# Residual projection and its statistics computed in node attention, whole turns in edge attention, node operands in PSUM

## The edit

In edge attention the sixteen records of four-column products per chunk become eight turns of all 128 columns, into one bank for the denominator and one for the maximum; ScalarE picks every 32nd column in two copies. The product with `res_W` and its statistics leave node relations; node attention loads `x3` again, turns it, multiplies and keeps the statistics. Some operands of VectorE move from SBUF to PSUM in node mean, node mlp, node relations and node attention. In node mlp a product with a table of nodes that have edges stands in place of a comparison. In node relations the turn of packed rows and its copy come later in the order of a step.

```diff
@@ node_mean
+            dve.tensor_copy(ps_rdeg[:, 0:K * NCH], S["rdeg"][:, :]).then_inc(s_rdeg, 1)
+            dve.wait_ge(s_rdeg, 1)
...
-                                  columns(S["rdeg"], c).unsqueeze(2).to_broadcast([P, K, F]),
+                                  columns(ps_rdeg, c).unsqueeze(2).to_broadcast([P, K, F]),
@@ node_mlp
-                    pe.wait_ge(s_up, c - 1)
+                    pe.wait_ge(s_most, c - 1)
...
-                dve.tensor_tensor(four(up[:, u % 2, :]), four(ps_a[u % 2][:, :]), part(u, 1), ALU.subtract).then_inc(s_up, 1)
+                dve.tensor_tensor(four(ps_a[u % 2][:, :]), four(ps_a[u % 2][:, :]), part(u, 1), ALU.subtract).then_inc(s_up, 1)
...
-                dve.tensor_tensor(top[:, u % 2, :], far[:, u % 2, :], up[:, u % 2, :], ALU.max).then_inc(s_top, 1)
+                dve.tensor_tensor(ps_a[u % 2][:, :], far[:, u % 2, :], ps_a[u % 2][:, :], ALU.max).then_inc(s_top, 1)
...
-                dve.scalar_tensor_tensor(most[:, u % 2, :], top[:, u % 2, :], -BIG / 8, top[:, u % 2, :], ALU.is_gt, ALU.mult).then_inc(s_most, 1)
+                has = S["node_has"][:, bass.ds(c, 1), :].rearrange("p c k -> p (c k)").unsqueeze(2).to_broadcast([P, K, F])
+                dve.tensor_tensor(four(most[:, u % 2, :]), four(ps_a[u % 2][:, :]), has, ALU.mult).then_inc(s_most, 1)
@@ node_relations
-                    pe.wait_ge(s_pre, c - 1)
+                    pe.wait_ge(s_y, c - 1)
...
-            def project(c, q, u):
-                pe.wait_ge(s_yT, c + 1)
-                if reused(c, 1):
-                    pe.wait_ge(s_rst, c)
-                pe.matmul(ps_r[:, :], S["res_w"][:, :], oT[:, u % 4, :], start=True, stop=True).then_inc(s_res, 1)
-
...
-            run_chunks(pe, (unpack, 11), (turn, 0), (multiply, 1), (turn_out, 7), (table, 8), (project, 9), (pack, 10))
+            run_chunks(pe, (turn, 0), (multiply, 1), (unpack, 11), (turn_out, 7), (table, 8), (pack, 10))
...
-            act.dma_start(S["res_w"][:, :], D["L3_gnn_res_W"]).then_inc(s_w, 16)
...
-            act.wait_ge(s_w, 80)
+            act.wait_ge(s_w, 64)
...
-            run_chunks(act, (deviation, 4), (copy_packed, 11), (copy, 0), (copy_out, 7), (normalise, 6), (copy_table, 8),
+            run_chunks(act, (deviation, 4), (copy, 0), (copy_packed, 11), (copy_out, 7), (normalise, 6), (copy_table, 8),
...
-            dve.wait_ge(s_w, 80)
+            dve.wait_ge(s_w, 64)
...
-                    ins = dve.scalar_tensor_tensor(pre[:, u % 2, f], agg[:, u, f], S["rroot"][:, bass.ds(c * K + k, 1)], ps_o[u % 2][:, f], ALU.mult, ALU.add)
+                    ins = dve.scalar_tensor_tensor(ps_o[u % 2][:, f], agg[:, u, f], S["rroot"][:, bass.ds(c * K + k, 1)], ps_o[u % 2][:, f], ALU.mult, ALU.add)
...
-                dve.scalar_tensor_tensor(y[:, u, :], pre[:, u % 2, :], 0.0, x[:, u, :], ALU.max, ALU.add).then_inc(s_y, 1)
+                dve.scalar_tensor_tensor(y[:, u, :], ps_o[u % 2][:, :], 0.0, x[:, u, :], ALU.max, ALU.add).then_inc(s_y, 1)
...
-
-            def statistics(c, q, u):
-                dve.wait_ge(s_res, c + 1)
-                short = isinstance(c, int) and c == NCH - 1
-                bank = ps_r[:, :]
-                seen = bank.rearrange("f (k p) -> f k p", k=K)[:, :, 0:LAST // K] if short else bank
-                dve.nop(nofuse=True)
-                dve.bn_stats(S["res_stats"][:, bass.ds(c * 6, 6)], seen).then_inc(s_rst, 1)
...
-                       (moments, 3), (statistics, 10))
+                       (moments, 3))
@@ edge_attention
         ps_o = [r.ps(f"o{i}") for i in range(2)]
-        ps_d = [r.ps(f"d{i}") for i in range(2)]
+        ps_d = r.ps("d")
+        ps_t = r.ps("t")
         s_gate = r.sems("gate")
...
                     pe.transpose(ps_o[u % 2][:, k * F:(k + 1) * F], cols[:, k, :], S["ident"][:, :])
-                cols = [t.rearrange("f (p k) -> f k p", k=K) for t in (den[:, u, :], top[:, u, 1:CH + 1])]
-                for k in range(K):
-                    for j in range(2):
-                        at = (2 * k + j) * H
-                        ins = pe.matmul(ps_d[u % 2][:, at:at + H], cols[j][:, k, :], S["head_first"][:, :], start=True, stop=True)
+                if reused(c, 1):
+                    pe.wait_ge(s_out, c)
+                for bank, t in ((ps_d, den[:, u, :]), (ps_t, top[:, u, 1:CH + 1])):
+                    cols = t.rearrange("f (p k) -> f k p", k=K)
+                    for k in range(K):
+                        ins = pe.transpose(bank[:, k * F:(k + 1) * F], cols[:, k, :], S["ident"][:, :])
                 ins.then_inc(s_back, 1)
...
                 act.activation(row[:, :, 0:F], ps_o[u % 2][:, :].rearrange("p (k f) -> p k f", k=K), ACT.Copy)
-                act.activation(row[:, :, F:W3], ps_d[u % 2][:, 0:K * 2 * H].rearrange("p (k f) -> p k f", k=K),
-                               ACT.Copy).then_inc(s_out, 1)
+                for j, bank in enumerate((ps_d, ps_t)):
+                    ins = act.activation(row[:, :, F + j * H:F + (j + 1) * H],
+                                         bank[:, :].rearrange("p (k h c) -> p k h c", k=K, h=H)[:, :, :, 0], ACT.Copy)
+                ins.then_inc(s_out, 1)
@@ node_attention
-        wgt = r.sb("wgt", [P, 2, 2, K * H])
...
+        x = r.sb("x", [P, SLOTS, CH])
+        xT = r.sb("xT", [P, 2, CH])
...
+        ps_x = [r.ps(f"x{i}") for i in range(2)]
+        ps_r = [r.ps(f"r{i}") for i in range(2)]
+        ps_w = [r.ps(f"w{i}") for i in range(2)]
...
...
+            def load_x(c, q, u):
+                if reused(c, SLOTS):
+                    sp.wait_ge(s_turned, c - SLOTS + 1)
+                sp.nop(nofuse=True)
+                sp.dma_start(x[:, u, :], rows(D["x3"], c)).then_inc(s_x[u], 16)
+
...
-            run_chunks(sp, (load_own, 0), (store, 6))
+            run_chunks(sp, (load_own, 0), (load_x, 0), (store, 6))
...
-                    ins = dve.tensor_tensor(wgt[:, v, j, :], ex[:, v, j, :], flat, ALU.mult)
+                    ins = dve.tensor_tensor(ps_w[v][:, j * K * H:(j + 1) * K * H], ex[:, v, j, :], flat, ALU.mult)
...
-                    w4 = wgt[:, v, j, :].rearrange("p (k h) -> p k h", k=K).unsqueeze(3).to_broadcast([P, K, H, HC])
+                    w4 = ps_w[v][:, j * K * H:(j + 1) * K * H].rearrange("p (k h) -> p k h", k=K).unsqueeze(3).to_broadcast([P, K, H, HC])
...
-            run_chunks(dve, (exponents, 0), (weigh, 1), (statistics, 3))
+            def projected(c, q, u):
+                dve.wait_ge(s_res, c + 1)
+                short = isinstance(c, int) and c == NCH - 1
+                bank = ps_r[u % 2][:, :]
+                seen = bank.rearrange("f (k p) -> f k p", k=K)[:, :, 0:LAST // K] if short else bank
+                dve.nop(nofuse=True)
+                dve.bn_stats(S["res_stats"][:, bass.ds(c * 6, 6)], seen).then_inc(s_rst, 1)
+
+            run_chunks(dve, (exponents, 0), (weigh, 1), (statistics, 3), (projected, 2))
...
+            act.dma_start(S["res_w"][:, :], D["L3_gnn_res_W"]).then_inc(s_resw, 16)
...
+            def copy(c, q, u):
+                act.wait_ge(s_turned, c + 1)
+                if reused(c, 2):
+                    act.wait_ge(s_res, c - 1)
+                act.activation(xT[:, u % 2, :], ps_x[u % 2][:, :], ACT.Copy).then_inc(s_T, 1)
+
...
-            run_chunks(act, (exponentials, 0), (leave, 2))
+            run_chunks(act, (exponentials, 0), (copy, 0), (leave, 2))
...
-            run_chunks(pe, (add, 1))
+            def turn(c, q, u):
+                pe.wait_ge(s_x[u], 16 * (q + 1))
+                if reused(c, 2):
+                    pe.wait_ge(s_T, c - 1)
+                for k in range(K):
+                    ins = pe.transpose(ps_x[u % 2][:, k * P:(k + 1) * P], x[:, u, k * F:(k + 1) * F], S["ident"][:, :])
+                ins.then_inc(s_turned, 1)
+
+            def project(c, q, u):
+                pe.wait_ge(s_T, c + 1)
+                if reused(c, 2):
+                    pe.wait_ge(s_rst, c - 1)
+                pe.matmul(ps_r[u % 2][:, :], S["res_w"][:, :], xT[:, u % 2, :], start=True, stop=True).then_inc(s_res, 1)
+
+            pe.wait_ge(s_resw, 16)
+            run_chunks(pe, (turn, 0), (project, 1), (add, 1))
@@ build
-             "has": r.sb("has", [HI, LO]), "base": r.sb("base", [1, NCH], i32), "rank4": r.sb("rank4", [P, NCH], i32),
+             "has": r.sb("has", [HI, LO]), "node_has": r.sb("node_has", [P, NCH, K]),
+             "base": r.sb("base", [1, NCH], i32), "rank4": r.sb("rank4", [P, NCH], i32),
```

## The computation

```python
deg = max(segment_sum(1, dst), 1)
x = layernorm(x + l2norm(concat(x, segment_sum(x[src], dst) / deg) @ W0.T + b0))
x = layernorm(x + (x + relu(concat(x, segment_max(edge_features, dst)) @ W_mlp + b_mlp)))
x = layernorm(x + relu(segment_sum(relation_message[src], dst) * deg**-0.5 + x @ loop_weight))
# attention layer, 4 heads of 32 channels, self loops added to the edges
h = (x @ W).reshape(n, 4, 32)
alpha = leaky_relu(a_src[src] + a_dst[dst])
ex = exp(alpha - segment_max(alpha, dst)[dst])
out = segment_sum(h[src] * ex / segment_sum(ex, dst)[dst], dst) + bias
identity = batchnorm(x @ res_W + res_b)          # needs mean and variance over all nodes
x = layernorm(x + relu(layernorm(batchnorm(out)) + identity))
```

## Baseline

| what | value |
|---|---|
| median of three runs | 4868.82 us (4847.64 to 4876.13) |
| the profiled execution | 4852.12 us, span 4850.4 us |
| TensorE, VectorE, ScalarE, GpSimd busy | 76%, 72%, 49%, 71% of the span |
| TensorE's granted clock, slices of edge attention | 5 tenths |
| mean of one copy of the four-column products, L1869 | 192 ns |
| mean of one product with `res_W` (two per chunk), L1532 | 600 ns |
| mean of its statistics (one per chunk), L1659 | 663 ns |

### Profiler output for the unedited kernel

The page is one execution under the profiler, slowest core; times in us unless marked ns, Lnnn a source line. Parts: engine busy times, 40 slices in busy tenths (PEclk is TensorE's granted clock), DMA queues, the critical chain, the costliest instruction groups (busy, mean ns, idle before and its releaser), DMA issues. The chain is left out here.

```text
span 4850.4 us, 89795 instructions
## 1 busy us (share of the span) xinstructions
PE 3665.3 (76%) x20057; PEld 2908.7 (60%) x20144; DVE 3499.0 (72%) x12072; ACT 2372.5 (49%) x6479; POOL 3443.0 (71%) x3543
## 2 busy tenths in 40 slices
PE   5666566657777788879997888868888866555998
PEld 3444466655555555545554666658888865555887
DVE  6666566665444788868886777768888866666888
ACT  1111377764444566645554777734444421111788
POOL 6777677767776777757776777567666637775688
PEclk8666899989999999999998999955555556777999
DMA  5555455547776666645554666534333335555566
GB/s 153 151 150 149 127 155 150 154 127 218 210 210 201 195 208 208 203 113 133 134 133 128 202 200 200 181 82 99 94 92 91 89 96 158 157 157 153 187 225 197
DMA packets 465242, 760.00 MB, mean 157 GB/s; under 512 B 130157, under 2 KB 206840, under 8 KB 465084
## 3 DMA queue, kind: packets, MB, share of 16 engines
q1 hardware_dynamic: 351708, 519.78, 32.8%
q0 software_dynamic: 109760, 235.43, 21.0%
q10 hardware_dynamic: 3616, 3.10, 0.2%
HBM read 468.03 MB, written 289.92 MB: 156 GB/s over the span
## 5 line engine op out<-in xcount | busy, mean ns | idle before, releaser
L135 POOL DMA_INDIRECT n_agg<-tmp_agg,all_last_idx x784 | 787.8, 1005 | 283.4 <-issue 238.3
L135 POOL DMA_INDIRECT e_src<-tmp_x,all_src_idx x784 | 740.8, 945 | 286.6 <-issue 233.5
L135 POOL DMA_INDIRECT e_src<-tmp_table,all_src_idx x392 | 390.6, 997 | 228.9 <-issue 181.8
L135 POOL DMA_INDIRECT n_agg<-tmp_att,all_last_idx x392 | 390.9, 997 | 195.6 <-issue 119.2
L514 ACT ACTIVATE n_out<-n_y,n_shift,n_rs 128x128 f32<-128x128 f32 x1176 | 480.7, 481 | 0.0
L135 POOL DMA_INDIRECT e_src<-in_x,all_src_idx x392 | 381.0, 972 | 130.1 <-issue 118.9
L135 POOL DMA_INDIRECT n_peak<-tmp_peak,all_last_idx x392 | 375.4, 958 | 136.8 <-issue 94.7
L2013 PE MATMUL n_ps_t<-all_ident,n_part 128*128 128x128 f32 x784 | 224.6, 382 | 218.9 <-DVE n_part L1972 218.7
L1281 PE MATMUL e_ps_y<-e_basis,e_xT 128*128 128x512 f32 x784 | 354.7, 595 | 0.0
L2013 PEld LDWEIGHTS n_ps_t<-all_ident,n_part 128*128 128x128 f32 x784 | 175.2, 276 | 242.8 <-DVE n_part L1972 199.9
L893 DVE TENSOR_TENSOR_SCAN e_run<-e_gate,e_run,e_ps_h 128x512 f32<-128x512 bf16 x97 | 124.1, 1279 | 238.6 <-PE e_ps_h L938 238.6
(11 more groups left out here) (340 smaller groups left out, 11704.9 us busy)
## 6 DMA issues: line engine op xcount, KB each, us to landing
tmp_x<-n_out SPq DMA_DIRECT2D x294, 256.0 KB
tmp_agg<-e_out SPq DMA_DIRECT2D x196, 256.0 KB
tmp_peak<-e_out SPq DMA_DIRECT2D x98, 512.0 KB, 3.1
n_x<-tmp_x SPq DMA_DIRECT2D x196, 256.0 KB
tmp_table<-n_tab SPq DMA_DIRECT2D x98, 272.0 KB
tmp_att<-e_out SPq DMA_DIRECT2D x98, 272.0 KB
n_own<-tmp_table SPq DMA_DIRECT2D x98, 272.0 KB
e_keep<-tmp_keep SPq DMA_DIRECT2D x196, 128.0 KB
```

Source lines behind the costliest of these rows:

```text
L135: pool.indirect_dma_start(out[:, k * width:(k + 1) * width], None, table, bass.IndirectOffsetOnAxis(ap=index[:, k:k + 1], axis=0)).then_in ...
```

## Forecast, written ahead of the run

The prediction took a TensorE-ScalarE ring to bound edge attention and GpSimd's gathers the node stages. Gains of 80 us in edge attention and net 10 elsewhere led to 4,775 us, between 4,715 and 4,820.

## Timing with the edit

Faster: a run takes 3.4% less time than it did.

The changed kernel takes 4703.52 us (median of four runs, 4689.16 to 4708.2) where the kernel before takes 4867.56; the ratio is 0.9664, 95% interval 0.9626 to 0.9701.

A forecast was written before the change was run, and what follows sets the result against it.

The forecast's parts named there:

- the node stages: All stages but edge attention: they follow GpSimd's gathers, and their changes come to a net gain of 10 us.
- The prediction's mechanism: Edge attention: TensorE and ScalarE wait for each other each chunk; whole turns make VectorE the limit, saving 80 us.
- The step that failed: Node relations: four gathers make 5.36 us per chunk and wait for no engine, so removing the projection saves little.
- The projection's move: From node relations to node attention: saves little by itself, since its products and statistics were hidden.
- Operands in PSUM: VectorE operands moved to PSUM may ease the gathers in four stages, by an estimated 20 us together.
- the added load: Node attention: traffic rises from 156 to an estimated 200 GB/s, and its gathers may slow by 10 us.
- the strongest way to the other side: Edge and node attention: clock near half speed, turns costing both passes, extra copy 20 us: 4,920 us; slower 0.02.

## Looking back

### Why the prediction was right about the direction and wrong about the size

**The main cause, and what was right.** The main cause of the gain is edge attention, over half of the 144 us by which the two profiled executions differ: it went from 744 to 664 us, and the prediction had priced it at 80 us. The miss lies in the node stages: the prediction summed them to a gain of 10 us, and they gave 64 (15 in node mean, 41 in node relations, 22 in node attention, less 14 in node mlp). In edge attention, with the whole turns alone the kernel took 4764.7 us against 4853.9. The prediction's mechanism held: a ring, in which TensorE and ScalarE wait for each other once in every chunk, paced the stage, TensorE fell from about 6.3 to 4.0 us per chunk (234 us of 400 for 59 chunks) and VectorE became the limit (383 us of 400). The products counted through the ring and not by their own time: with the products kept and ScalarE's copy out one step later, the stage took 661 us, although TensorE was busy 371 us of 400 at the lower clock level (granted clock 0.50).

**The step that failed: node relations follows GpSimd's gathers, so what leaves it saves little.** The prediction read that four gathers make 5.36 us per chunk and that GpSimd waits for no other engine, and took from it that the gathers were the limit of node relations. Node relations gained 41 us. Its limit was a second ring over the same two engines, 5.34 us long: packed turn, turn, product and turn of the output on TensorE, then ScalarE's copy, normalising, table copies and packed copy, for which the packed turn waits. The edit of order that puts the packed turn behind the product, to which the prediction gave no time at all, gained 31 us of it alone (520 to 489 us, the kernel 4822.9 against 4869.4). With the packed turn put back to the front in the changed kernel, the kernel took 62 us longer (4765.3 against 4703.5) and the stage 545 us in place of 479; 28 of these 66 us lie above the 517 us that the old order took with the projection still there, and came with slower steps at a granted clock of 0.90 in place of 1.00. Faster gathers alone left the stage at 517 us.

**Why the gathers looked like the limit.** Left alone, four gathers take 4 x (0.94 + 0.30) = 4.96 us, less than the ring. In the kernel before about one in four (64 of 269) started while VectorE ran an operation with both operands in SBUF and took longer, 1.29 us in the step that the timeline shows, which makes 5.31 us, nearly the ring's step. A gather that drifts forward into that operation is held until it ends, so GpSimd kept the step of the ring without ever waiting on a semaphore, and the hold stood in the trace as the gather's own time. That reading fits the timelines; that the hold was slack is what the run with operands in PSUM shows, where the gathers took 0.948 us and the stage became only 3 us shorter.

**The projection's move was worth nothing by itself.** The prediction said that it was hidden in node relations, and in the kernel before that holds: with it still there and only the order changed the stage took 489 us; with the order changed and the projection gone, 495. Once the ring was gone the gathers did set the pace, and there the operand in PSUM counted: 479 us in the changed kernel, where a gather takes 0.950 us, close to its unhindered 0.94. With the old order and operands in PSUM the stage took 517 us with the projection and 545 without it. What the projection's leaving is worth beside the new order and the operands in PSUM is not shown: no run has these two with the projection still there, and with the new order alone TensorE was already busy 346 us of 360.

**Operands in PSUM, mis-sized.** The prediction gave them an estimated 20 us over four stages and charged node attention 10 us for the added load. Alone they gained 40 us (4814.3 against 4853.9): 15 in node mean and 21 in node attention, where the gathers do set the pace, 3 in node relations, none in node mlp. In the whole change node attention still gained 22 us at 216 GB/s, so the added load cost nothing that the stage shows. In node attention a gather took 0.997 us in the mean before and 0.944 after; over its 392 gathers that is 21 us.

**What the strongest way to the other side rested on.** The prediction's way to a slower kernel needed a clock that stays low and turns that cost as much as both passes. The turns' loads of weights were busy 154 us where those of the products had been 442. The granted clock in edge attention rose from 0.57 to 0.74 only, and it did not matter, since VectorE set the pace.

**The parts together.** 0.9816 x 0.991 x 0.9929 for turns, operands and order alone is 0.9659; the whole change measured 0.9664, within the intervals of the three. Node mlp took about 491 us in some profiled executions and 505 to 512 in others: two executions with that stage's code unchanged show 510 and 512, with gathers of 1.01 us in the mean where the shorter ones have 0.96, so the 14 us that it lost in the pair of traces isn't put down to the change. The traces show what differs. Between 1620 and 2060 us of the longer ones, 66 to 74 of about 340 gathers start while VectorE subtracts the gathered rows from `x` (`n_far`, both operands in SBUF in either kernel) and take 1.22 to 1.24 us in the mean, and `n_far` itself waits for a gather to land, 66.7 us in all in the kernel after; in the kernel before no gather starts in it there and it has no such wait (with the operands in PSUM alone, 492 us, 82 gathers start in it, but late in it: 1.01 us). What brings an execution into one or the other stays open.

### What to carry to other kernels

When every engine waits on another a little, look for the ring: follow one step through the timeline from a copy to the same copy of the next chunk, and move out of it whatever is only queued in between; two changes of order, one of a lag and one of two lines, gained 67 and 47 us of the kernel's median here (83 and 31 us in their stages). A queue that waits for no semaphore isn't proven the limit; compare its unhindered time, the mode of its durations, with the step, since held instructions carry their waiting inside their duration. And expect a gain from taking work off an engine only where the ring runs through that work or the engine is itself the limit.

### What the runs showed of the hardware

A gather issued by GpSimd was held when it started during a VectorE operation of 128 x 512 float32 elements with two operands in SBUF, and ran about its usual 0.94 us from that operation's end: 1.29 us in the step shown of node relations, and not held by the same operation with one operand in PSUM (0.94 us). The Trainium skill, SBUF — State Buffer, section Who interferes with whom, states that a VectorE instruction with two SBUF inputs contends with a GpSimd instruction that reads SBUF; the traces agree in that, with 1.29 against 0.94 us. The same section of the Trainium skill makes the shared ports an exclusive lock and says that the order of issue decides who blocks; with the gather first, the traces do not show VectorE blocked. GpSimd and VectorE in node mlp of the kernel before:

```profile
1804.54 0.98 POOL L135 DMA_INDIRECT n_peak<-tmp_peak,all_last_idx  x1 [0.30 <-issue]
```

```profile
1804.91 0.66 DVE L1157 TENSOR_TENSOR n_far<-n_x,n_peak 128x512 f32<-128x512 f32 x1
```

VectorE's operation starts 0.37 us behind the gather's start, with both operands in SBUF, and takes 0.66 us, the mean of its group (659 ns); the gather takes 0.98. It is not a single case: 79 of these operations start 0.30 to 0.40 us behind a gather's start and take 0.66 us in the mean. So here only the start of a gather was open to the hold.

The other was the clock: with the old order of node relations and operands in PSUM, taking the projection off TensorE lowered its busy time from 310 to 274 us of 360 and its granted clock from 1.00 to 0.90, and the stage went from 517 to 545 us. Busy time alone does not tell the clock, though: in edge attention with the products kept and the copy out later, TensorE was busy 371 us of 400 at a granted clock of 0.50, and with the whole turns alone 241 us at 0.65.
